# The end of a fused patch-attention kernel: the last pair of patches, the last chunk and the rest of the third chunk in tail programs of their own, norms in two parts of the heads, old state read as two sums

## What was changed

The loops of all engines end with pair 31 loaded and multiplied, and each engine then runs a `tail()` that writes out its order for the rest by hand. The tables for the last two chunks go. The chunk rounds of chunk 2 from 30 on leave the loops of TensorE and VectorE and are placed in the tails. For the keys of chunk 3 the squares, the inverse roots, the scaling, the turning and their products go in two parts of 8 and 4 heads; the projection of the keys starts before that of the gate, and ScalarE loads its table for Gelu ahead. The state that chunk 3 reads is taken as two sums in PSUM, the old state (`state`) and what chunk 2 adds to it (`added`), in place of one read of their sum. The old state's part goes through the output product by itself, and chunk 3's own part is added to it in PSUM. The products of the unit matrix are 16 in the tail where there were 70.

What goes, and the program that issues the DMAs:

```diff
             n = POINTS * (step - CPAIRS) + point
             both = [(j, n - ROUNDS * j) for j in range(CHUNKS) if 0 <= n - ROUNDS * j < LENGTH]
-            both = [(j, BESIDE_LAST.get(r, LENGTH) if j == CHUNKS - 2 and r >= 35 else r) for j, r in both]
-            return both[::-1] if step >= PAIRS else both
+            return both
...
-        BESIDE_LAST = {35: 39, 36: 40, 39: 41, 41: 42, 44: 43, 47: 44, 49: 58, 52: 45, 53: 46, 59: 47, 60: 48, 61: 49, 62: 50, 65: 51, 68: 52}
-        QUIET = {6: (4, 2), 7: (1, 2), 10: (9, 2), 12: (4, 2), 40: (28, 0), 41: (2, 0), 45: (2, 0), 47: (8, 0)}
...
-            def __init__(self, last):
-                self.k_scale, self.kT, self.k_sum, self.norm, self.rates = (15, 16, 15, 15, 17) if last else (16, 17, 18, 19, 22)
-                self.q_mm, self.q_sq, self.q_sum, self.q_rstd = ((14, 14), 15, 16, 16) if last else ((18, 19), 19, 19, 19)
-                self.q_scale, self.qT, self.grams = (19, 20, 21) if last else (21, 23, 24)
-                self.v_mm, self.v_sq, self.v_sum, self.v_rstd = ((17, 17), 18, 19, 20) if last else ((26, 27), 27, 27, 28)
-                self.rhs, self.old, self.invert, self.update = (32, 28, 30, 32) if last else (29, 30, 30, 33)
...
+            for t in range(3, PAIRS):
...
+            chunk(BESIDE, 32)
+            chunk(BESIDE, 34)
+            for r in (25, 26, 32, 34):
+                chunk(LAST, r)
+            chunk(BESIDE, 52)
+            sp.wait_ge(S["res_ready"], LAST + 1)
+            settled(sp)
+            sp.dma_start(out[LAST], last_res).then_inc(S["out_done"], 16)
```

TensorE:

```diff
+            def gram_pairs(m, first, pairs, bank):
+                settled(pe)
+                for i in range(first, first + pairs):
+                    for odd in range(2):
+                        for g in range(NG):
+                            rows, tokens = slice(64 * odd, 64 * odd + 64), slice(G * g, G * g + G)
+                            last = mm(PS[tokens, bank + odd, (i - first) * G:(i - first + 1) * G],
+                                      kT[rows, i, odd, 0, tokens], kT[rows, i, odd, m, tokens])
+                return last
...
+            def read_part(a, source, first):
+                settled(pe)
+                for b in range(OWN):
+                    for i in range(2):
+                        at = 4 * 512 + (a * OWN + b) * 4 * BLK
+                        last = nc.tensor.matmul(flat[64 * i:64 * i + 64, at:at + 4 * BLK].rearrange("p (o m t) -> p o m t", o=2, m=2),
+                                                source[:, 2 * a + i, b, :], kT[:, 2 * a + i, :, :, BLK * b:BLK * (b + 1)],
+                                                start=first and b == 0, stop=not first, skip_group_check=True)
+                return last
+            def tail():
+                a, b = PAIRS - 1, BESIDE
+                turn_qk(a)
+                chunk(b, 30)
+                scores(a)
+                chunk(b, 31)
+                chunk(b, 32)
+                turn_probs(a)
+                patches(0)
+                attend(a)
+                patches(1, 2)
+                pe.wait_ge(S["attnT_ready"], LAST + 1)
...
+                last.then_inc(S["attn2_mm"], 1)
...
+                chunk(b, 33)
+                keep_busy(2, 3)
...
+                pe.wait_ge(S["w_ready"], 2 * b)
+                pe.wait_ge(S["fold_b"], 2)
+                last_project(0, 0, 0)
+                pe.wait_ge(S["mod_ready"], 3 * LAST + 1)
+                last_project(0, 0, 1).then_inc(S["k_mm"], 1)
+                last_project(0, 1, 0)
...
+                pe.wait_ge(S["x_low"], 2)
+                mm(PS[0:MOD_PAIR, 1, 0:P], mod1a[:, MOD_PAIR:2 * MOD_PAIR], x_aug[:, 0, :], True, False)
+                mm(PS[0:MOD_PAIR, 1, 0:P], mod1b[:, MOD_PAIR:2 * MOD_PAIR], x_aug[:, 1, :], False, True).then_inc(S["mod_mm"], 1)
...
+                pe.wait_ge(S["kq_ready"], 2 * LAST + 2)
+                for i in range(2):
+                    last = turn(PS[:, 3, i * P:(i + 1) * P], kq[:, (4 + i) * P:(5 + i) * P])
+                last.then_inc(S["kT_mm"], 1)
+                pe.wait_ge(S["kqT_ready"], 4 * LAST + 1)
...
+                gram_pairs(0, 0, 4, 4).then_inc(S["gram_mm"], 1)
...
+                gram_pairs(0, 4, 2, 2).then_inc(S["gram_mm"], 1)
+                last_project(1, 1, 0)
+                last_project(1, 1, 1).then_inc(S["q_mm"], 1)
+                chunk(b, 40)
...
+                last_project(2, 0, 0)
+                last_project(2, 0, 1)
+                last_project(2, 1, 0)
+                last_project(2, 1, 1).then_inc(S["vproj_mm"], 1)
+                chunk(b, 41)
...
+                chunk(b, 43)
+                pe.wait_ge(S["kqT_ready"], 4 * LAST + 4)
+                read_part(0, state, True)
+                chunk(b, 44)
+                read_part(1, state, True)
+                read_part(0, added, False).then_inc(S["old_mm"], 1)
+                chunk(b, 58)
+                read_part(1, added, False).then_inc(S["old_mm"], 1)
+                gram_pairs(1, 0, 6, 0).then_inc(S["gram_mm"], 1)
+                pe.wait_ge(S["state_ready"], 3 * b + 3)
+                read_part(2, state, True)
+                read_part(2, added, False).then_inc(S["old_mm"], 1)
+                pe.wait_ge(S["wT_ready"], LAST)
...
+                last.then_inc(S["w_mm"], 1)
+                pe.wait_ge(S["vs_ready"], LAST + 1)
+                for i in range(HH):
+                    last = mm(PS[:, 2, 0:ATT], last_oldT[:, i, :], wo[:, i, :], i == 0, False)
+                chunk(b, 45)
...
+                last_solve(range(0, 8), 6).then_inc(S["y_mm"], 1)
+                pe.wait_ge(S["dT_ready"], LAST + 2)
...
+                chunk(b, 47)
...
+                chunk(b, 48)
+                chunk(b, 49)
...
             def between(t, point):
                 prologue(t, point)
                 for j, r in in_flight(t, point):
-                    chunk(j, r)
-            for t in range(STEPS):
```

ScalarE, cut to the preloaded table, the squares, the added state and the two reads of the old state:

```diff
+                act.activation(table_in[:, :], mod_bias[:, 0:1], ACT.Gelu)
...
+                    act.activation(sq[:, cols], rows_at(LAST, 0)[:, cols], ACT.Square, scale=HD ** -0.5).then_inc(S["sq_ready"], 1)
...
+                    act.activation(added[:, 2 * n:2 * n + 2, :, :].rearrange("p i (g a) d -> p g i (a d)", g=NG),
...
+                for m, dst, signal in ((0, wT, "wT_ready"), (1, last_oldT, "oldT_ready")):
+                    for o in range(2):
+                        last = act.activation(dst.rearrange("p (a o) (b t) -> p o a b t", o=2, b=OWN)[:, o, :, :, :], old_of[:, m, :, o, :, :], ACT.Copy)
+                    last.then_inc(S[signal], 1)
...
+                act.activation(last_gated, PS[:, 3, 0:ATT], ACT.Square, scale=float(ATT) ** -0.5, accum_out=last_tr[:, 2:3]).then_inc(S["fsq_ready"], 1)
```

VectorE (GpSimd has the small steps of the norms and the powers in the same parts):

```diff
+            def last_moments(n, cols, source):
+                dve.wait_ge(S["sq_ready"], 3 * LAST + n + 1)
+                dve.tensor_reduce(ssq[:, cols], source, AX, ALU.add).then_inc(S["ssq_ready"], 1)
...
+            def tail():
+                a, b = PAIRS - 1, BESIDE
+                add_biases(a)
+                maximum(a)
+                invert_small(b)
+                divide(a)
+                join(b, 4, 3).then_inc(S["sub_step"], 1)
+                dve.wait_ge(S["attn2_mm"], LAST + 1)
+                dve.tensor_tensor(attn, PS[:, 0, 0:ATT], bv_rows[:, LAST, :], ALU.add).then_inc(S["attn_ready"], 1)
+                dve.wait_ge(S["attn_ready"], LAST + 1)
...
+                update(b, 0)
+                dve.wait_ge(S["proj_mm"], LAST + 1)
+                dve.tensor_reduce(zneg, PS[:, 3, 0:ATT], AX, ALU.max, negate=True).then_inc(S["zneg_ready"], 1)
+                update(b, 1)
+                chunk(LAST, 8)
+                subtract_old(b)
...
+                join(b, 8, 5).then_inc(S["d_ready"], 1)
+                last_moments(0, slice(0, 8), heads(sq)[:, 0:8, :])
+                last_moments(1, slice(8, HEADS), heads(sq)[:, 8:HEADS, :])
...
+                for n, mine in enumerate((slice(0, 8), slice(8, HEADS))):
+                    dve.wait_ge(S["rs_ready"], 3 * LAST + n + 1)
...
+                dve.tensor_reduce(norm[:, 2, :], heads(sq), AX, ALU.add).then_inc(S["ksum_ready"], 1)
...
+                chunk(b, 39)
+                for n, (bank, mine) in enumerate(((4, slice(0, 8)), (2, slice(8, HEADS)))):
+                    pairs = (mine.stop - mine.start) // 2
+                    dve.wait_ge(S["gram_mm"], 2 * LAST + n + 1)
+                    dve.tensor_tensor(split(nmat[:, mine, :]), PS[:, bank:bank + 2, 0:pairs * G].rearrange("p o (i t) -> p o i t", i=pairs),
...
+                dve.tensor_tensor(n16, nmat[:, :, 0:BLK], nmat[:, :, BLK:2 * BLK], ALU.add).then_inc(S["n_sum"], 1)
+                chunk(LAST, RATES)
...
+                dve.tensor_tensor(n16, n16, norm[:, 5, :].unsqueeze(2).to_broadcast([P, HEADS, BLK]), ALU.mult).then_inc(S["n16_ready"], 1)
+                last_moments(2, slice(HEADS, 2 * HEADS), heads(sq))
```

(105 more changed lines are left out.)

508 lines of the change are left out of this document (367 added, 141 removed).

## The computation

```python
# token attention: weights of their own for each of the 64 patches, softmax over the batch
q = einsum('bnf,nfd->bnd', flat, Wq) + bq                 # k and v likewise
attn = einsum('nbc,cnd->bnd', softmax(einsum('bnd,cnd->nbc', q, k) / sqrt(192)), v)
att = ln(attn) + flat @ p1_w + p1_b
h = softmax(((((att @ w0 + b0) @ w1 + b1) @ w2 + b2) @ w3 + b3) @ w4 + b4 + att @ p2_w + p2_b)
...
# delta-rule attention, a scan over the 64 tokens of each image, 12 heads of 64
x = ln(h); xn = ln(x)                                     # h + attention(x) goes on
k = ln(xn @ Wk.T + 0.1 * (gelu(xn @ w1.T + b1) @ w2.T + b2))   # v and q likewise, per head
def step(M, kvq):
    k_t, v_t, q_t = kvq
    out_t = einsum('bhdk,bhk->bhd', M, q_t)
    kn = k_t / (norm(k_t) + 1e-6)
    pred = einsum('bhdk,bhk->bhd', M, kn)
    coef = pred + lr * (pred - v_t)
    return M - einsum('bhd,bhk->bhdk', coef, kn), out_t
out = sigmoid(x @ Wg.T + bg) * (outs @ Wo.T)
...
h = h + out
h = h + ln((relu(ln(h) @ W1.T + b1) @ W2.T + b2) @ Wo.T + bo) # feed-forward
```

## Where the time went without the edit

| | us |
|---|---|
| median of 3 runs | 553.59 (553.28 to 564.51) |
| the profiled execution, its own time | 557.0 |
| its span, slowest core (core 2) | 555.2 |
| spans of the 8 cores | 536.6 to 555.2 |
| mean granted clock of TensorE, core 2 | 0.895 |
| busy in the span: TensorE | 437.4 (79%) |
| VectorE | 214.9 (39%) |
| ScalarE | 126.1 (23%) |
| GpSimd | 81.6 (15%) |

### Profiler output for the unedited kernel

The page is one execution under the profiler, slowest core; times in us unless marked ns, Lnnn a source line. Parts: engine busy times, 40 slices in busy tenths (PEclk is TensorE's granted clock), DMA queues, the critical chain, the costliest instruction groups (busy, mean ns, idle before and its releaser), DMA issues.

```text
span 555.2 us, 9869 instructions; the slowest of 8 cores (536.6 to 555.2 us)
## 1 busy us (share of the span) xinstructions
PE 437.4 (79%) x3986; PEld 270.6 (49%) x3986; DVE 214.9 (39%) x544; ACT 126.1 (23%) x353; POOL 81.6 (15%) x145
## 2 busy tenths in 40 slices
PE   0462999939869699796949999892799997976794
PEld 0131778916525354353526455551455556844583
DVE  0020121012885215347222475640225647547462
ACT  0010110101113333211307322121174213341110
POOL 0000000000201003213101240400003313123201
PEclk9865999969898979897979999997699999997787
DMA  8999999999998989989998899999579950000010
GB/s 245 327 347 343 335 344 319 294 327 345 291 306 273 324 285 315 333 289 315 352 299 307 311 330 331 317 342 292 195 254 322 360 228 9 10 0 15 1 24 8
DMA packets 30131, 142.48 MB, mean 257 GB/s; under 512 B 14420, under 2 KB 16405, under 8 KB 21141
## 3 DMA queue, kind: packets, MB, share of 16 engines
q1 hardware_dynamic: 30086, 141.85, 77.1%
HBM read 140.67 MB, written 1.18 MB: 255 GB/s over the span
## 4 chain that ended last, share of the span: by engine, by line
PE 43%; DMA 31%; DVE 11%; SPq 8%; issue 3%; POOL 2%; ACT 2%; POOLq 0%; ACTq 0%; DVEq 0%
PE PS L390 38%; DMA xt<-in_x 22%; SPq L349 5%; PE PS L393 4%; DMA i_scratch<-region 4%; DMA region<-n_scratch 3%; POOL region L910 2%; SPq L315 2%; DMA n_scratch<-region 2%; PE PS L625 1%; DVE region L1161 1%; DVE region L1175 1%; DVE region L1181 1%; ACT region L787 1%; DVE region L1152 1%
## 5 line engine op out<-in xcount | busy, mean ns | idle before, releaser
L390 PE MATMUL PS<-w_kv,xt 128*64 128x384 f32 x768 | 158.0, 537 | 80.2 <-DMA xt<-in_x 80.2
L390 PEld LDWEIGHTS PS<-w_kv,xt 128*64 128x64 f32 x768 | 49.9, 146 | 136.7 <-DMA xt<-in_x 82.3
L390 PE MATMUL PS<-region 64*64 64x64 f32 (+5 forms) x1304 | 84.8, 279 | 3.7 <-DVE region L1259 2.1
L390 PEld LDWEIGHTS PS<-region 64*64 64x64 f32 (+3 forms) x1304 | 75.0, 155 | 10.0 <-issue 7.5
L880 ACT ACTIVATE probs<-PS,nmax 32x64 f32<-32x64 f32 x64 | 19.6, 306 | 210.2 <-DVE nmax L1414 209.4
L1404 DVE TENSOR_TENSOR pair_kT<-PS,params 96x256 f32<-96x256 f32 x32 | 13.4, 420 | 118.8 <-PE PS L390 118.8
L910 POOL TENSOR_TENSOR region<-region,powers 128x12 f32<-128x12 f32 (+2 forms) x32 | 46.4, 1451 | 67.6 <-DVE region L1224 54.1
L390 PE MATMUL PS<-w_q,xt 128*32 128x192 f32 x768 | 44.9, 338 | 0.0
L981 POOL COPY x_own<-xt 128x48 f32<-128x48 f32 x64 | 13.8, 269 | 211.6 <-DMA xt<-in_x 153.1
L390 PE MATMUL PS<-cw,region 128*128 128x512 f32 (+5 forms) x96 | 37.8, 524 | 0.0
L907 POOL TENSOR_TENSOR region<-region,powers 128x1 f32<-128x1 f32 (+1 forms) x24 | 4.8, 200 | 183.5 <-DVE region L1175 87.9
(11 more groups left out here) (165 smaller groups left out, 500.0 us busy)
## 6 DMA issues: line engine op xcount, KB each, us to landing
w_kv<-in_Wkv SPq DMA_DIRECT2D x32, 2304.0 KB, 12.8
w_q<-in_Wq SPq DMA_DIRECT2D x32, 1152.0 KB, 15.5
xt<-in_x SPq DMA_DIRECT2D x32, 384.0 KB, 11.9
region<-in_w SPq DMA_DIRECT2D x3, 2304.0 KB, 39.2
params<-in_params SPq DMA_DIRECT2D x1, 1217.0 KB, 19.1
cw<-in_kqvT SPq DMA_DIRECT2D x1, 1158.0 KB
region<-in_folds SPq DMA_DIRECT2D x1, 608.0 KB, 20.2
region<-in_w0T SPq DMA_DIRECT2D x1, 579.0 KB, 32.0
```

The lines of the kernel that those rows point to most:

```text
L390: return nc.tensor.matmul(dst, lhsT, rhs, start=first, stop=last)
```

## Timing with the edit

Change in run time: -3.7%.

The changed kernel takes 532.12 us (median of 4 runs, 530.62 to 533.71) where the kernel before takes 553.43 (4 runs, 552.10 to 564.51); the high end there is a disturbed run that the ratio leaves out. The ratio is 0.9626, 95% interval 0.9569 to 0.9683: faster by 20.7 us by the ratio, 21.3 by the medians. The forecast was 541 us, 533 to 549, so the direction was right and the size too small.

A forecast was written before the change was run, and what follows sets the result against it. Behind the last arrival, one chain through chunk 3 and the engines' fixed orders with chunk 2's rest set the end; streaming stays. Terms -5 - 4 - 11 + 3.5 + 4 = -12.5 us, from 553.59 to about 541 us, range 533 to 549.

The forecast's parts named there:

- the term for pair 31: Start of the tail: key and query biases ahead of chunk 2's inversion, patch products moved from before the attention product; 5 us gained.
- Keys: Chunk 3's keys ahead of scaling: 8 heads first, earlier key projection, Gelu's table loaded ahead; 4 us gained.
- The inversion: Chunk 3's inversion ahead of VectorE's feed-forward wait: up to 11 us gained, less 3.5 for reads and 4 for TensorE becoming limit.
- 3.5 us for the reads: Before chunk 3's solve: the second sum adds three state reads of about 1.2 us at full clock, costing 3.5 us.
- Behind the solve: After chunk 3's solve: interleaving chunk 2's feed-forward roughly gives back what the smaller copies save; no net term.
- The uncertain clock: Between keys and solve: TensorE work at uncertain clock with far fewer filler products; 4 us lost for TensorE becoming the limit.
- The strongest way to the other side: TensorE bounds keys to solve near clock 0.7, feed-forward held up; about 546 us, not 2% faster (within 2%: 0.35).

## Review

### Why the prediction fell short

The kernel went from 553.4 to 532.1 us. On the profiled executions 19.5 us were gained behind the last streamed product: from there to the end it took 95.4 us in the mean of the 8 cores before, and 75.9 after. The rest of the 21.3 us lies within the scatter of the stream's arrival, which differs by up to 16 us between cores. The main cause is the start of this stretch, the attention of the last pair of patches (pair 31): chunk 3's attention rows come 9.2 us earlier, and with that stage put back in its old order, and nothing else, this end stretch was 84.9 us, 9.0 longer, and the kernel took 539.2 us. By the mean span of the 8 cores, which depends less on the arrival, that is 530.7 us for 521.9. The forecast of 12.5 us fell 7.0 short of the 19.5, and 4.2 of these are in the term for pair 31.

- **Pair 31, forecast 5 us, measured 9.2: the term that failed.** The prediction let the biases of the keys and queries go ahead of chunk 2's inversion on VectorE, and said "With the patch products moved out from in front of the attention product, I count 5 us". It seems to have taken TensorE's wait of 3.09 us for the biased keys as the price of VectorE's order. That wait was only what was left: TensorE had also filled the time with two state reads ahead of the pair's turning, and they too moved behind it. The keys came 5.9 us earlier (11.3 to 5.4 us behind the last streamed product), and from there to the rows it took 5.2 us in place of 8.4, without six filler products and most of the patch products in between, and without the half clock: behind its wait TensorE had taken 0.65 us for the scores on seven of eight cores, and takes 0.42 now. How much of these 3.2 us each of them is worth, no run parts. With VectorE's inversion of chunk 2 alone put back ahead of pair 31, the end came 7.1 us later and the kernel took 542.0 us (mean span 530.5): of the 9.0 us of the stage the inversion in front of the pair is most. 5.9 us is the delay itself. The rest is a price of the mixture, so it is no exact share of the old stage: TensorE, with its reads moved away, idled 6 us, then ran at a granted clock of 0.50, and the rows came 8.0 us later.
- **Keys, forecast 4 us, measured 4.6** (rows to blocks stored, 29.6 to 25.1). The size was right, but one of its reasons was not: the power over 8 heads took 2.45 us, hardly less than the 2.86 that 12 took before. It started together with VectorE's product of the squares with the gains. Without that product it took 1.64 us, and the end stretch was 0.9 us shorter; the kernel's time (535.0 us) does not tell the two apart.
- **The inversion, forecast 11 us gained and 7.5 given back, measured 3.3 net** (blocks stored to solve, 28.1 to 24.8). The place of the inversion is worth what was said: it starts 5.7 us behind the store in place of 16.2, and with it put behind the update the solve came 9.2 us later and the kernel took 543.9 us. TensorE's path through the old state does take over, as said: VectorE waits 6.71 us for it. But the part "3.5 us for the reads" was wrong in kind. With the state read as one sum, three reads fewer, the update started only 0.5 us earlier in the mean of the cores, and TensorE, having idled 1.8 us, ran much of the output products at 0.50. The solve came 1.2 us later than with two sums, and the time did not change (532.7 us). With seven filler products in that idle time as well, the output products ran at full clock, and the solve came at 60.3 us behind the last streamed product, where two sums have 60.4. So the extra reads had no net price. Either they stood in time in which TensorE would have waited for the state's additions, or those additions cost VectorE as much; no run parts the two. That the net of 3.5 us was met so closely is then in part luck, as one of the two terms taken off it was not there.
- **Behind the solve, forecast nothing, measured 2.5** (18.0 to 15.5). The interleaved feed-forward of chunk 2 did not cost what the smaller copies save: on the slowest cores, solve to output product went from 5.1 to 3.3 us, where the copies of `c` and the read-out are shared by ScalarE and VectorE in parts. The rest is in the feed-forward's own last steps. No run isolates this.
- **The clock.** The uncertain clock was priced as a loss of its own, and it went the other way. In four windows that cut the end stretch at the rows, the stored blocks and the solve, it is 1.00, 0.93, 0.93 and 0.88 where it was 0.91, 0.89, 0.82 and 0.81, with 16 filler products in place of 70. Between 518.0 and 524.5 us of the kernel before, TensorE ran at 0.51 through state reads and chunk 2's feed-forward while VectorE did nothing; that is the wait of 6.69 us. Its row of idle time did not say that half-speed products made much of it:

```profile
518.00:524.50 6.50, 6.46 (x72) 5.11 (x72) 0.00 (x0) 0.80 (x3) 0.00 (x0) 0.51 0.01 3
```

The Trainium skill, "TensorE: Matmul & The Clock Gate", section "Part 1: The HAM clock gate", gives the clock gate two levels, 1.2 and 2.4 GHz, set by how busy TensorE has been recently. The stretches that are all at one level here, at 0.50 and 1.00, agree.

The strongest way to the other side that was named, TensorE at a clock near 0.7 between keys and solve and a held-up feed-forward, about 546 us, did not occur. Its own two gains, 5 and 4 us off 553.59, would give 544.6.

### What to carry to other kernels

When two strands of work share in-order engines, price a move at the head of the later strand by the milestone, not by the one wait that the profile names: work of the other strand on the waiting engine has hidden part of the delay. Check that the stretch behind it is tight, by delaying its start once; here 9.0 of 9.5 us went through to the end. Work that fills a bottleneck engine's waiting time can be free, or better than free, if idle time would lower TensorE's clock.

### What the runs showed of the hardware

**A product on VectorE with two operands in SBUF held up GpSimd, if it began no later than GpSimd's instruction.** A power of 8 columns took 2.45 us beside such a product of 0.96 us, both from 480.35 on, and 1.63 or 1.64 without it on all 8 cores. Other rows, each the same on all 8 cores, narrow this down. In the kernel before, the power of 12 columns took 2.86 us behind a product with two operands in SBUF that had begun 0.26 us earlier, and 2.27 behind an addition of 1.22 us that had begun 0.17 us earlier but took one operand from PSUM. In the changed kernel, a product with two operands in SBUF that began 0.1 to 0.85 us into a power of 12 columns left it at 2.27, and itself took 0.96, as the same form does elsewhere. The Trainium skill, "SBUF — State Buffer", section "Who interferes with whom", says that a VectorE instruction with two inputs in SBUF contends with a GpSimd instruction that reads SBUF. The trace agrees where the product began first or together, with 0.81 and 0.59 us of delay, and shows none where it came later. Splitting an operation on GpSimd gains little if the half that counts begins beside such a product.

**Idle time of under 2 us could be followed by half speed on TensorE.** With the old state read as one sum, the 24 instructions of the output products took up to 6.4 us behind waits of 1.06 and 1.82 us, and on five of eight cores the clock was at 0.50 for the 5.2 us behind the second wait. With 7 filler products in the second gap they took 4.1 us on every core. In the changed kernel a gap of 1.83 us ahead of the same products left the clock at 1.00, so such a gap alone does not decide it; what else does is open.
